# A routed expert layer behind a convolution and attention: SyncE's transfers in a new order, and inverse roots by Newton's steps on VectorE

### Which function is being tuned?

```
x = x + conv(group_norm(x))            # (8, 64, 16, 16); 9 taps whose weights are computed from the pixels
t = tokens of x                        # 2048 tokens of 64 channels
t = t + attention(layer_norm(t))       # with gates r, f, z
n = layer_norm(t)                      # the second norm: (t - mean) / sqrt(var + 1e-5)
logits = n @ router_w.T                # 8 experts
gates = the two largest softmax values, divided by their sum
t = t + sum over the two chosen experts of gate * (silu(n @ w1.T) * (n @ w3.T)) @ w2.T     # 682 hidden
```

### What was edited?

SyncE's order: slot 0's weights are issued first, as soon as the experts of slots 0 to 4 are known, ahead of slot 0's rows. Behind the second list, rows of slot s go first, and then weights up to slot s + 2 (`AHEAD` = 2), where before weights of slots 5 to 7 went first and later the weights of slot s itself behind its rows. Second norm: for blocks 1 to 3, `pow2` moves from GpSimd to VectorE. It is a first guess from the number's bits and three Newton steps of three instructions, each waiting for the one before. `oh_1` moves ahead of it. (In the second list, two semaphores become one; nothing else changes there.)

```
+AHEAD = 2
+ROOT_BITS, ROOT_STEPS = 0x5f3759df, 3
...
-ve2_1 top_1 nls_2 gsh_1 mx0_3 nb2_1 oh_1 gt_1 nm0_3 pos_1 nls_3 mix_2 mx1_3 t2_2 st2_2 mv2_2 ve2_2 nr1_3 lga_2
-top_2 oh_2 gsh_2 pos_2 gt_2 nb2_2 heads_2 mix_3 t2_3 lga_3 st2_3 mv2_3 ve2_3 top_3 oh_3 gsh_3 pos_3 gt_3 n2_3""".split()
...
+nls_2 oh_1 pow2_1 gsh_1 mx0_3 nb2_1 gt_1 nm0_3 pos_1 nls_3 mix_2 mx1_3 t2_2 st2_2 mv2_2 ve2_2 nr1_3 lga_2 top_2
+oh_2 pow2_2 gsh_2 pos_2 gt_2 nb2_2 heads_2 mix_3 t2_3 lga_3 st2_3 mv2_3 ve2_3 top_3 oh_3 pow2_3 gsh_3 pos_3 gt_3
+n2_3""".split()
...
+            sp.wait_ge(S["table"], 1)
+            load_weights(0)
             sp.wait_ge(S["table"], 2)
-            expert, row = expert_of(0), row_of(0)
-            load_rows(0, row)
-            load_weights(0, expert)
+            load_rows(0)
...
             sp.wait_ge(S["table"], 4)
-            for s in range(HEAD, WRING):
-                load_weights(s)
+            asked = HEAD
             for s in range(HEAD, SLOTS):
                 if s < SLOTS - DIRECT:
                     load_rows(s)
                 if HEAD < s <= HEAD + DIRECT:
                     load_rows(SLOTS - DIRECT + s - HEAD - 1)
-                if WRING <= s:
-                    sp.wait_ge(S["down_done"], CHUNKS // 2 * (s - WRING + 1))
-                    load_weights(s)
+                weights = s + AHEAD if s == HEAD else s + AHEAD + 1
+                for u in range(asked, min(weights, SLOTS)):
+                    if u >= WRING:
+                        sp.wait_ge(S["down_done"], CHUNKS // 2 * (u - WRING + 1))
+                    load_weights(u)
+                asked = max(asked, weights)
...
+                elif name == "pow2":
+                    dve.wait_ge(S["ve2"], n + 1)
+                    v.tensor_scalar(ln_rs[:, 1, n].bitcast(I32), ln_ve[:, 1, n].bitcast(I32), -0.5, float(ROOT_BITS),
+                                    ALU.mult, ALU.add).then_inc(S["root"], 1)
+                    for i in range(ROOT_STEPS):
+                        k = 3 * i + (3 * ROOT_STEPS) * (n - 1) + 1
+                        dve.wait_ge(S["root"], k)
+                        v.tensor_tensor(root[:], ln_rs[:, 1, n], ln_rs[:, 1, n], ALU.mult).then_inc(S["root"], 1)
+                        dve.wait_ge(S["root"], k + 1)
+                        v.scalar_tensor_tensor(root[:], root[:], -0.5, ln_ve[:, 1, n], ALU.mult, ALU.mult).then_inc(S["root"], 1)
+                        dve.wait_ge(S["root"], k + 2)
+                        v.scalar_tensor_tensor(ln_rs[:, 1, n], root[:], 1.5, ln_rs[:, 1, n], ALU.add,
+                                               ALU.mult).then_inc(S["root" if i < ROOT_STEPS - 1 else "pow2"], 1)
```

More of the change, by code:

```diff
@@ L104 @@
 gex_3 x0_0""".split()
-FRONT_POOL = """gnp_0 gnp_1 pow1_0 pow1_1 pow1_2 pow2_0 pow1_3 sc0_0 sc1_0 pow2_1 sc2_0 sc3_0 sc0_1 sc1_1 pow2_2 sc2_1 sc3_1
-sc0_2 sc1_2 pow2_3 sc2_2 sc3_2 sc0_3 sc1_3 sc2_3 sc3_3""".split()
+FRONT_POOL = """gnp_0 gnp_1 pow1_0 pow1_1 pow1_2 pow2_0 pow1_3 sc0_0 sc1_0 sc2_0 sc3_0 sc0_1 sc1_1 sc2_1 sc3_1 sc0_2 sc1_2 sc2_2
+sc3_2 sc0_3 sc1_3 sc2_3 sc3_3""".split()
 BANK = dict(gna=7, hid=7, cw=7, nl=7, rkb=7, tx=3, n1T=4, U=4, fo=4, S0=5, PT0=5, RF=5, S1=6, PT1=6, Z=6)
@@ L142, in build @@
         gn_bias = sb("gn_bias", [P, BLOCKS])
+        root = sb("root", [P, TILES])
         minus_half = sb("minus_half", [P, TILES])
@@ L231, in build @@
         tpA tpB tpC tpD tpE tT ttok st1 mv1 ve1 pow1 nb1 n1 n1T q k cw cwe nl lnsd nls S0 S1 mx0 mx1 ex0 ex1 rs0 rs1 nm0 nm1
-        PT0 PT1 pe0 pe1 U ue RF Z trf tz mix fo lga t2 st2 mv2 ve2 pow2 nb2 n2 max top oh0 both rka pick pos gsh0 gsh gex
+        PT0 PT1 pe0 pe1 U ue RF Z trf tz mix fo lga t2 st2 mv2 ve2 pow2 root nb2 n2 max top oh0 both rka pick pos gsh0 gsh gex
         rz0 rz1 rz2 rz3 gt""".split()
         others = """avg_in early_in late_in span_in fill_in pads_zero half_set ones_set dest_set half_b scattered_open scattered scattered_last head_totals head_step totals over busy_set table_in tiles_of pairs_of left_of entries moved
-        moved_zero upto hops first2 first first_row passed passed_x s_sum table T_ready xT_ready up_ready silu_ready h_ready down_done ysb_ready
+        moved_zero upto hops first first_row passed passed_x s_sum table T_ready xT_ready up_ready silu_ready h_ready down_done ysb_ready
         half_folded tok_ready gated onehot fin_ready out_ready stored""".split()
@@ L293, in row_of, with load_weights, load_rows @@
                 return sp.value_load(table[0:1, 0, s:s + 1], min_val=0, max_val=(XS_TILES - 2) * P)
-            def load_weights(s, e=None):
-                e = expert_of(s) if e is None else e
+            def load_weights(s):
+                e = expert_of(s)
                 sp.dma_start(wbuf[:, s % WRING, :], wall[bass.ds(e, 1)].rearrange("e p c -> (e p) c")).then_inc(w_in[s % WRING], 16)
-            def load_rows(s, row=None):
+            def load_rows(s):
                 if XRING <= s < SLOTS - DIRECT:
                     sp.wait_ge(ys_out[(s - XRING) % YRING], ys_landed(s - XRING))
-                row = row_of(s) if row is None else row
+                row = row_of(s)
                 if s == 0:
@@ L769, in list_2 @@
                 dve.wait_ge(S["upto"], 1)
-                v.tensor_scalar_min(first2[:], cols["pairs2"][0:1], upto[:, EXPERTS - 1:EXPERTS]).then_inc(S["first2"], 1)
+                v.tensor_scalar_min(first2[:], cols["pairs2"][0:1], upto[:, EXPERTS - 1:EXPERTS]).then_inc(S["first"], 1)
                 dve.wait_ge(S["hops"], 2)
                 v.tensor_tensor(hops[:, 0], hops[:, 0], hops[:, 1], ALU.add).then_inc(S["hops"], 1)
-                dve.wait_ge(S["first2"], 1)
+                dve.wait_ge(S["first"], 1)
                 v.scalar_tensor_tensor(first[:], first2[:], 0.5, cols["slots"][0:1], ALU.mult, ALU.add).then_inc(S["first"], 1)
-                dve.wait_ge(S["first"], 1)
+                dve.wait_ge(S["first"], 2)
                 v.tensor_scalar(first_row[:], first[:], float(P), moved[:, 0:1], ALU.mult, ALU.add).then_inc(S["first_row"], 1)
```

8 lines of the change are left out of this document (4 added, 4 removed).

### Where does the old version spend its time?

One profiled execution on the slowest core, in us unless ns is written; L12 is line 12 of the kernel. 1 busy time (PEld: TensorE's weight loads), 2 busy tenths in 40 slices (PEclk: granted clock), 3 DMA queues, 4 the chain that ended last, 5 costly groups with the idle time before them and its releaser, 6 DMA issues.

```text
span 196.0 us, 4535 instructions
## 1 busy us (share of the span) xinstructions
PE 175.7 (90%) x1511; PEld 127.7 (65%) x1511; DVE 117.6 (60%) x460; ACT 112.3 (57%) x304; POOL 82.4 (42%) x98
## 2 busy tenths in 40 slices
PE   5999999999887878669976999999999999779994
PEld 1467787586653534367755677777777778678863
DVE  2577767668674876757765255557777555525500
ACT  3002689977968471366655466666666655526503
POOL 8310122003587877877233333334444337512300
PEclk9999999999999999999999999999999999969999
DMA  5999000000001000674728242373362735484063
GB/s 144 372 372 342 27 0 0 0 5 0 7 24 30 28 23 31 179 260 85 242 78 332 55 125 75 121 223 113 118 222 91 250 99 192 122 250 169 17 210 111
DMA packets 11294, 25.21 MB, mean 129 GB/s; under 512 B 3062, under 2 KB 6390, under 8 KB 11144
## 3 DMA queue, kind: packets, MB, share of 16 engines
q1 hardware_dynamic: 9064, 22.61, 36.1%
q0 software_dynamic: 2208, 2.31, 3.7%
HBM read 22.09 MB, written 7.50 MB: 151 GB/s over the span
## 4 chain that ended last, share of the span: by engine, by line
PE 61%; DMA 11%; POOL 10%; issue 9%; DVE 4%; SPq 2%; ACT 1%; POOLq 0%; DVEq 0%; ACTq 0%
PE bank L1048 14%; PE bank L1064 11%; POOL xs L393 8%; PE bank L1049 7%; PE bank L905 5%; PE bank L935 4%; DMA xsl<-xs 3%; DMA xs<-xrow,pos 2%; PE bank L951 2%; PE bank L1029 2%; DMA ys<-yrow,xsl 2%; PE bank L1122 2%; DMA wbuf<-in_wall 2%; PE bank L848 2%; DMA xin<-in_x 1%
## 5 line engine op out<-in xcount | busy, mean ns | idle before, releaser
L821 DVE TENSOR_TENSOR hbuf<-hbuf,bank 128x512 f32<-128x512 f32 (+2 forms) x69 | 36.7, 531 | 40.7 <-ACT hbuf L506 34.2
L1048 PE MATMUL bank<-xT,wbuf 64*128 64x256 f32 (+2 forms) x276 | 57.7, 349 | 3.4 <-DMA wbuf<-in_wall 1.8
L1049 PE MATMUL bank<-xT,wbuf 64*128 64x256 f32 (+2 forms) x276 | 59.7, 356 | 0.0
L405 POOL DMA_INDIRECT ys<-yrow,xsl x37 | 35.9, 970 | 54.5 <-DVE yrow L812 49.0
L1048 PEld LDWEIGHTS bank<-xT,wbuf 64*128 64x128 f32 x276 | 45.4, 193 | 11.6 <-issue 9.2
L1049 PEld LDWEIGHTS bank<-xT,wbuf 64*128 64x128 f32 x276 | 44.4, 193 | 0.0
L506 ACT ACTIVATE hbuf<-bank 128x512 f32<-128x512 f32 (+1 forms) x46 | 24.5, 532 | 27.0 <-PE bank L1049 27.0
L393 POOL DMA_INDIRECT xs<-xrow,pos x32 | 31.9, 997 | 10.5 <-issue 8.8
L1064 PE MATMUL bank<-hbuf,wbuf 128*64 128x256 f32 (+1 forms) x276 | 30.2, 353 | 0.0
L1064 PEld LDWEIGHTS bank<-hbuf,wbuf 128*64 128x64 f32 x276 | 17.3, 137 | 7.6 <-issue 2.7
L382 POOL TENSOR_TENSOR ln_rs<-ln_ve,minus_half 128x4 f32<-128x4 f32 x8 | 8.2, 1020 | 31.1 <-DVE ln_ve L594 31.1
(11 more groups left out here) (177 smaller groups left out, 269.5 us busy)
## 6 DMA issues: line engine op xcount, KB each, us to landing
wbuf<-in_wall SPq DMA_DIRECT2D x23, 576.0 KB, 3.9
xs<-in_fill SPq DMA_DIRECT2D x4, 1139.0 KB, 11.8
xsl<-xs SPq DMA_DIRECT2D x16, 67.0 KB, 1.9
yfin<-ys SPq DMA_DIRECT2D x4, 256.0 KB, 3.9
ys<-yrow,xsl POOLq DMA_INDIRECT x37, 2.8
xin<-in_x SPq DMA_DIRECT2D x4, 128.0 KB, 3.7
xs<-xrow,pos POOLq DMA_INDIRECT x32, 2.3
out<-y_out SPq DMA_DIRECT2D x4, 128.0 KB, 1.8
```

The costliest lines, as they stand in the source:

```text
L405: g.indirect_dma_start(ys, bass.IndirectOffsetOnAxis(ap=dest, axis=0), yrow[:, s % YRING, a, :], None).then_inc(ys_out[s % YRING], 16)
L821: last = v.tensor_tensor(hbuf[:, q % HRING, 0:wide2], hbuf[:, q % HRING, 0:wide2], bank[PAIRS_UP + i][:, 0:wide2], ALU.mult)
L1048: t.matmul(bank[i][:, to], wbuf[0:C, s % WRING, col:col + P], xT[0:C, s % 2, low], start=True, stop=True)
L1049: last = t.matmul(bank[PAIRS_UP + i][:, to], wbuf[C:P, s % WRING, col:col + P], xT[C:P, s % 2, high], start=True, stop=True)
```

### How fast was the old version?

| | |
|---|---|
| time, median of 3 runs (197.2, 202.42, 199.78) | 199.78 us |
| profiled execution: its own time | 197.84 us |
| profiled execution: span from first to last instruction | 196.0 us |
| busy: PE, PEld, DVE, ACT, POOL | 175.7, 127.7, 117.6, 112.3, 82.4 us |
| chain that ended last, by engine | PE 61%, DMA 11%, POOL 10%, issue 9%, DVE 4% |
| mean granted clock of TensorE, share of 2.4 GHz | 0.991 |

### Faster or slower?

Change in run time: -1.1%.

| | before | after |
|---|---|---|
| median over 20 executions each | 199.44 us (197.2 to 203.27) | 197.38 us (195.01 to 201.64) |
| ratio after to before, with its 95% interval | | 0.989 [0.986, 0.993] |
| profiled execution used here: time, span | 197.84, 196.0 us | 195.19, 193.4 us |

The change saves about 1%, 2.1 us, where 3.5 were forecast; 197.38 lies inside the range given (192.8 to 198.3) and above its middle.

The account below looks back on a forecast made before the run. Bound: GpSimd's scatters and roots to about 89 us, then TensorE, stopped by late rows and weights. Terms +1.95, -0.27, -2.11 and -3.05 sum to -3.5 us, from 198.8 to 195.3 us; range 192.8 to 198.3.

Parts of the forecast that it names:

- Rows ahead of weights at slot 5, and slot 2: SyncE's queue: TensorE's waits for rows go, 2.11 us at slot 5 and 0.27 us at slot 2.
- Newton's steps: VectorE, blocks 1 to 3: ten new dependent instructions per block, nine strides of 0.20 us and 0.10 for the last.
- N: Time of the ten new VectorE instructions per block: 1.9 us, bounds 1.6 and 3.6.
- The start of slot 0: Front, through ScalarE's exponential of block 3: slot 0's first products start 1.95 us later, at 85.4 instead of 83.43.
- Slot 0's weights ahead of its rows: I take nothing: SyncE's first list: weights land early, gain priced at nothing, at most 1.1 us if the fillers gave way.
- Slot 19's weights: Tail: weights issued two stops earlier remove TensorE's 1.80 us wait and the half-clock stretch, a gain of 3.05 us.
- the 0.61 for slot 19's rows: Tail: TensorE's 0.61 us wait for slot 19's rows, behind a write-back of slot 13, was forecast to stay.
- rival 3: Tail gives less: rows of slot 20 or 19 come later than TensorE; sum -2.0 us, 196.8 us, chance 0.07.
- Rival 2: TensorE's clock falls in the front behind longer waits for ScalarE; sum -2.2 us, 196.6 us, chance 0.15.
- Rival 4: Slower, Newton chain dear on VectorE: sum up to +1.6 us, 200.4 us; chance 0.08 together with Rival 5.
- Rival 5: No change: the front's loss and the gains cancel; chance 0.08 together with Rival 4.
- Rival 1: Roots cost less on VectorE, or the tail gives 0.61 us more: sum -4.4 us, 194.4 us or lower, chance 0.20.

Follow-up runs that it names:

- e2: Changed kernel with SyncE's order as in the kernel before, so only the inverse roots move to VectorE; median 200.87 us, ratio 1.015 to the kernel before.
- e5: Changed kernel with slot 0's rows issued ahead of its weights again; median 199.18 us, ratio 0.985 to the kernel before.
- e10: Changed kernel with slot 0's rows ahead of its weights and, on ScalarE, their copy ahead of block 3's exponential; median of four executions 197.07 us, no ratio.
- e1: Changed kernel with the inverse roots back on GpSimd, so SyncE's new order alone; median 196.57 us, ratio 0.986 to the kernel before.
- e6: SyncE's new order with roots on GpSimd, but slot 0's rows ahead of its weights as before; median 194.64 us, ratio 0.971 to the kernel before.
- e12: Roots on GpSimd, slot 0's rows first, weights three slots ahead, rows of slots 19 and 20 back to back; 193.62 us, ratio 0.969 to the kernel before.
- e9: Changed kernel with six Newton steps in place of three; median 205.2 us, ratio 1.025 to the kernel before.

### Why was the prediction right, and where it was not?

The time fell inside the range, and the sign and the mechanism of each large term held. The sum promised 1.4 to 1.7 us too much, at the start of slot 0 and at slot 20; the range was wide enough to hold that. Step by step:

- **Rows ahead of weights at slot 5, and slot 2** (-2.38): right, -2.39 in the profile, -2.15 alone. The rows were asked for at 102.70, shifted (forecast 102.0), and nothing new waits there.
- **Newton's steps** (N = 1.9 from strides of 0.20): right. The strides are 0.196, and the two starts on ScalarE that hang on N alone came at +1.35 and +2.20 (forecast 1.37 and 2.46). The half alone costs 1.8 us.
- **The start of slot 0** (+1.95): too small, +2.73. For the path of the roots alone the term was right and somewhat large: in e2, at full clock and with the rows first, the exponential comes at 84.10 (forecast 84.39) and the start moves by 1.67. The rest was priced at nothing: 0.74 us are the matmuls at 72.48, which took 0.78 us longer at half clock, and 0.32, by the same run, are the rows, which came behind slot 0's weights. The forecast had them "there by about 83: in time"; the turn waited 0.98 us for them and ran at 84.13, shifted, because the way from the 18th scatter to the rows took 4.90 us (2.36 in e5 and 2.37 in e10, with the rows first). e10, which frees both rows and copy, won 0.89.
- **"Slot 0's weights ahead of its rows: I take nothing"**: the step that failed most, though the result hides it. I priced the gain and not the loss. The reading behind it, no idle time ahead of 83.43, overlooked the 0.86 us that TensorE waited for slot 0's rows at 81.18, so the turn, and the fillers behind it, hung on these rows already. With the roots on GpSimd the edit delays the first products by 2.2 us (e1 against e6), since its transfer holds up the scatters. In the changed kernel the roots delay the same start anyway, so it shows as 0.32 us in the execution used here, and as 1.84 in the pair with the long half-clock stretch.
- **Slot 19's weights** (-3.05): mis-sized, -1.95. The wait for weights and the half clock went as said, and the 0.61 for slot 19's rows stayed (0.73). But I took slot 20's stride of 2.81 as given, and did not ask what now stands ahead of slot 20's rows: slot 21's weights. That is rival 3, in part; e12 gives the term back by moving one transfer.
- **Rival 2** (clock in the front, -2.2, chance 0.15): its number lies nearest to the measured -2.06, but it is not the one cause. The clock did fall in the front; in the execution used here that cost 0.74 us, in the first profiled one 4.4 more, and a microsecond was lost at slot 20. As a mechanism it deserved far more than 0.15. The execution used here has a higher mean clock (0.991) than 12 of the 20 of the result, so these bullets account for one of the better ones.
- **Rival 4** (Newton dear) falls: the strides are 0.20, with a single one of 0.37 in block 3 (81.51 to 81.88). **Rival 5** (no change) falls by the interval. **Rival 1** falls with the strides.

What stays open: why the same wait of 2.66 us is followed by half clock in one execution and not in another, and how many executions of each kernel it meets. The mean granted clocks on record don't settle it: the middle one is 0.983 for the 20 executions of the changed kernel and 0.983 for the 33 of the kernel before beside the experiments, and three of either stand at 0.965 or 0.966. They are means over a whole execution and don't say where the clock fell.

### What carries over to other kernels?

When two halves of a change are forecast as a sum, run each alone: here one half gained some 2.5 us (e1) and the other lost about 2, and the first half with one of its own edits taken back (e6) gained some 4. A transfer that is asked for early is not free because nobody waits behind it: look for what shares the DMA engines at that moment, and at each place where a queue is re-ordered ask for every transfer, not only for the one that was late, what stands ahead of it now. Where TensorE's waits are lengthened, price the matmuls behind them at half clock as well: here it was 0.74 us of 2.73.

### What was not expected of the hardware?

- One wait, two clocks: behind the same 2.66 us of idle TensorE the granted clock from 62 to 70 was 0.50 in one execution and 1.00 in the other, and there, behind only 1.09 us, it was 0.58 from 72 to 76. Ahead of the same matmuls, e2_newton_only waited 1.08 us and its clock stayed at 1.00.
- A load of 576 KB issued 0.04 us ahead of a scatter lengthened the way from the scatter to the release of the rows that wait for it from 3.98 to 6.25 us; issued 0.42 us behind it (76.25 against 75.83 in after) it made it 4.90, where it is 2.36 and 2.37 with the load behind the rows (e5, e10).
- The lengthening of a dependent chain on VectorE cost more than itself in e9: 1.83 us more per block, 5.5 in all, moved the exponential at its end by 8.15.
